# A second exponential for the f16 part, and the last scaling of the row maxima in two operations

## The chip, the cores and the metric

The kernel runs on the 8 cores of one Trainium2 chip. Each core takes one half of the queries of one of four sequences and runs the same program on its own data; the cores exchange nothing. The metric is the device time of one execution in microseconds (us), that of the slowest core.

## The reference

One transformer layer over 4 sequences of 1024 tokens of width 128, cut to its two parts:

```python
x = x + layernorm(attn(layernorm(x), wq, wk, wv, wo))     # 16 heads of 64, causal mask, softmax
x = x + layernorm(ffn(layernorm(x), w_gate, w_up, w_down)) # int weights / 127, silu(gate) * up, 384 wide
```

All inputs and the result are f32. The kernel gets near f32 accuracy out of f16 matmuls by splitting each operand into a high part (the value as f16) and a low part (the f16 of what that leaves).

## The kernel before, in words

The work of a core is a pipeline over 16 heads (h = 0 to 15). Of each head the scores are made twice. First in the layout with queries on the partitions: five banks per head (an item `("s", h, c)`, bank `s_ps`, two buffers), from which VectorE takes the maximum over keys (L980, `part_max`). From those the kernel makes one negative maximum per query, scaled by 1/64 and rounded to f16 (`neg_max`, L988 and L992). TensorE turns them into a row (item "m", L565), ScalarE copies that row into the stacked query operand `qs_all` (L832), and so the second scores come out with the maximum already subtracted.

The second scores have keys on the partitions (item `("st", h, j)`, lines L640, L642 and L643). A head's keys are packed into five slots, j = 0 to 4, of 512 columns (slot 0) or 448 columns (the others). A slot is one bank of `st_ps`, which has two; slot n goes to bank n % 2. Per slot ScalarE takes the exponential from the bank into `p_f` in f32 (function `exp`, L846) and casts that into `p_hi` in f16 (function `high`, L853). GpSimd (for most slots, L1158) or VectorE (for 13 of 80, L1000) subtracts the two to get `p_lo`. Then TensorE multiplies `p_hi` and `p_lo` with the values (items "pv", L675, L676 and L679; for the last head "slot" items, L698, which also start on parts of a slot), VectorE divides by the row sum (L1008, L1012), and the output projection adds up in `y_ps`. After the last head follow two layernorms and the feed-forward part.

All engines walk the same list `ITEMS`, written by `schedule` and at both ends, each taking what is its own; every engine runs its instructions in order, and semaphores tie them together. Between the slots stand "misc" items: the projections of later heads (kinds x, k, q, v; ScalarE makes the high part, L837, VectorE the low part, L962), the rows of maxima (m) and the transposed outputs (o). SP issues all DMAs after the start, among them those that stack the k and q of the next pairs of heads.

Around the change these orders matter:

- ScalarE is one step behind with its casts: at item st(n) it runs `exp` of slot n and then `high` of the slot before, which the variable `pending` holds.
- The first exponential of slot n raises `exp_done`, and `scores` of slot n + 2 waits for that before it writes the same bank. The cast raises `hi_done`, for which `wait_hi` waits (GpSimd, VectorE, and TensorE for the last head).
- `exp` waits for the low part of the same slot of the head before, as `p_f` has one buffer for each slot. `high` waits, from head 2 on, for all products of the head two before (`pv_done`), as `p_hi` has two.
- `row_max` ends a head's maxima with three operations of VectorE: L988 for c = 3 and again for c = 4, each on one column with its scalar operand read from `part_max` (a pointer operand), and L992 on two columns with a constant as its only operand. L992 raises `neg_max_made`.

```python
ts(neg_max[:, h % 2, k:k + 1], part_max[:, h % 2, 2 + k:3 + k], part_max[:, h % 2, k:k + 1],
   1.0 / MAX_UNIT, ALU.min, ALU.mult)                                                   # L988
ts(neg_max[:, h % 2, 2:4], part_max[:, h % 2, 4:6], 1.0 / MAX_UNIT, None, ALU.mult)     # L992
```

Of the kernel before, what the change touches and what calls it, by code (L numbers as in the profile page):

```python
# [25 lines left out]
ACT = mybir.ActivationFunctionType  # L26
# [22 lines left out]
MAX_UNIT = 64.0  # L49
# [4 lines left out]
NS = len(SLOTS)  # L54


def width(t):
    return ROWS - GROUP * t


SLOT_WIDTH = [sum(width(t) for t in ts) for ts in SLOTS]
# [154 lines left out]
def build(nc, xk, xo, wq, wk, wv, wo, wg, wu, wd, ident_in, aux_q, aux_k, key_cols, key_ones, out):  # L216
    ctx = ExitStack()

    def sb(name, shape, dt):
        return ctx.enter_context(nc.sbuf_tensor(name, shape, dt))  # L220

    def pb(name, shape):
        return ctx.enter_context(nc.psum_tensor(name, shape, F32))

    def sem(name):
        return ctx.enter_context(nc.semaphore(name))

    with ctx:
# [34 lines left out]
        p_f = sb("p_f", [P, NS, CH], F32)  # L263
        p_hi = sb("p_hi", [P, 2, CHUNKS_P, GROUP], F16)
        p_lo = sb("p_lo", [P, 2, CHUNKS_P, GROUP], F16)
        part_max = sb("part_max", [P, 2, 6], F32)
        neg_max = sb("neg_max", [P, 2, BLOCKS], F16)
# [27 lines left out]
        st_ps = pb("st_ps", [P, 2, CH])  # L295
# [21 lines left out]
        def o_blocks(h, i0, i1):  # L317
# [32 lines left out]
        s_ready, max_done, neg_max_made = (  # L350
            sem(n) for n in ("s_ready", "max_done", "neg_max_made"))
        st_ready, exp_done = sem("st_ready"), sem("exp_done")
        hi_done = sem("hi_done")
        lo_done = {e: sem(f"lo_by_{e}") for e in ("dve", "pool")}
        pv_done, recip_done, o_done, y_done = (sem(n) for n in ("pv_done", "recip_done", "o_done", "y_done"))

# [7 lines left out]
        def misc_at(*task):  # L364
            return MISC.index(task)
# [11 lines left out]
            return sum(lo_by(*divmod(n, NS)) == engine for n in range(h * NS + j + 1))  # L377

        def wait_hi(eng, h, j):
            eng.wait_ge(hi_done, h * NS + j + 1)  # L380

        def wait_lo(eng, h, j):
            eng.wait_ge(lo_done[lo_by(h, j)], slots_by(lo_by(h, j), h, j))

        def slot_part(buf, h, j):
            c0 = SLOT_START[j]
            return buf[:, h % 2, c0:c0 + SLOT_WIDTH[j] // GROUP, :].rearrange("p c g -> p (c g)")
# [412 lines left out]
        def _(act):  # L800
# [11 lines left out]
            def output_weights(g):  # L812

                act.wait_ge(w_in[3], 16)
                two = slice(2 * g, 2 * g + 2)
                nc.scalar.activation(w_hi[:, 3, two, :], w_raw[:, 3, two, :], ACT.Copy, scale=W_SCALE
                                     ).then_inc(w_out_hi, 1)

            def ffn_weights(f):

                act.wait_ge(f_in, 48)
                nc.scalar.copy(fT[:, f, :], f_int[:, f, :]).then_inc(f_cast, 1)

            def misc(kind, u, half):
                n = misc_at(kind, u, half)
                act.wait_ge(misc_filled, n + 1)
                if kind == "m":
                    if u >= 2 * K_BUFS:
                        act.wait_ge(st_ready, (u - 2 * K_BUFS + 1) * NS)
                    else:  # L830
                        act.wait_ge(spare_in[u // 2], 32)
                    nc.scalar.copy(qs[(u // 2) % K_BUFS][u % 2][HEAD:HEAD + 1, 3, :],  # L832
                                   misc_bank(n)[HEAD:HEAD + 1, :]).then_inc(misc_hi, 1)
                    return
                wait_misc_dst(act, kind, u)
                (hi, _), scale = misc_dst(kind, u, half)
                nc.scalar.activation(hi, misc_src(n, kind), ACT.Copy, scale=scale).then_inc(misc_hi, 1)  # L837
                if (kind, u, half) in STAGED:
                    nc.scalar.activation(stage(kind, u, half), misc_src(n, kind), ACT.Copy, scale=scale).then_inc(staged, 1)

            def exp(h, j):

                act.wait_ge(st_ready, h * NS + j + 1)
                if h >= 1:
                    wait_lo(act, h - 1, j)
                nc.scalar.activation(p_f[:, j, 0:SLOT_WIDTH[j]], st_ps[:, (h * NS + j) % 2, 0:SLOT_WIDTH[j]],  # L846
                                     ACT.Exp).then_inc(exp_done, 1)

            def high(h, j):
                act.wait_ge(exp_done, h * NS + j + 1)  # L850
                if h >= 2:
                    act.wait_ge(pv_done, (h - 1) * BLOCKS)
                nc.scalar.copy(slot_part(p_hi, h, j), p_f[:, j, 0:SLOT_WIDTH[j]]).then_inc(hi_done, 1)  # L853

            pending = None
            for item in ITEMS:
                if item[0] == "misc":
                    misc(*item[1:])
                elif item[0] in ("st", "end"):
                    if item in OUTPUT_WEIGHTS:  # L860
                        output_weights(OUTPUT_WEIGHTS[item])
                    if item in FFN_WEIGHTS:
                        ffn_weights(FFN_WEIGHTS[item])
                    if item[0] == "st":
                        exp(*item[1:])
                    if pending:
                        high(*pending)
                    pending = item[1:]


            act.wait_ge(const_made, 1)
            nc.scalar.activation(warm[:, :], minus_half[:, :], ACT.Silu)
# [39 lines left out]
        def _(dve):  # L912
            tt, ts, stt = nc.vector.tensor_tensor, nc.vector.tensor_scalar, nc.vector.scalar_tensor_tensor
# [58 lines left out]
            def row_max(h, c):  # L972

                n = h * NM + c
                parts, cols = MAX_BANKS[c]
                dve.wait_ge(s_ready, n + 1)
                if c == 0 and h >= 2:
                    dve.wait_ge(neg_max_made, h - 1)
                keys = parts[0][2] * P
                nc.vector.tensor_reduce(part_max[:, h % 2, cols],  # L980
                                        s_ps[:, n % 2, 0:len(parts) * keys].rearrange("p (i k) -> p i k", k=keys),
                                        AX_X, ALU.max, negate=True).then_inc(max_done, 1)
                if c == NM - 2 and h >= 2:
                    dve.wait_ge(misc_filled, misc_at("m", h - 2, 0) + 1)
                if c >= NM - 2:
                    k = c - (NM - 2)
                    dve.wait_ge(max_done, n)
                    ts(neg_max[:, h % 2, k:k + 1], part_max[:, h % 2, 2 + k:3 + k], part_max[:, h % 2, k:k + 1],  # L988
                       1.0 / MAX_UNIT, ALU.min, ALU.mult)
                if c == NM - 1:  # L990
                    dve.wait_ge(max_done, n + 1)
                    ts(neg_max[:, h % 2, 2:4], part_max[:, h % 2, 4:6], 1.0 / MAX_UNIT, None, ALU.mult  # L992
                       ).then_inc(neg_max_made, 1)

            def split(h, j):
                if lo_by(h, j) == "dve":
# [269 lines left out]
```

## Time and profile before

| what | value |
| --- | --- |
| median of 3 runs | 169.71 us (169.36 to 171.47) |
| the profiled execution, own time | 171.18 us |
| span of its slowest core (core 2) | 169.4 us |
| spans of the 8 cores | 163.7 to 169.4 us |
| TensorE busy | 146.4 us, 86% of the span |
| VectorE busy | 135.1 us, 80% |
| ScalarE busy | 127.3 us, 75% |
| GpSimd busy | 108.6 us, 64% |
| granted TensorE clock, mean | 0.967 of full speed |

Times in rows are microseconds from the start of the span of core 2, and "mean ns" is nanoseconds for one instruction. PE is TensorE (its matmuls), DVE is VectorE, ACT ScalarE, POOL GpSimd, SP the engine that issues DMAs. A row names the line of the kernel, the operation, what it writes and what it reads, and its shape as partitions x elements. Where a row of the timeline ends in brackets, its engine was idle before it for that long, until the engine named had done the operation named. Recorded durations of neighbouring instructions on ScalarE and VectorE overlap a little; what an instruction takes from its engine's time is the distance from its start to the start of the next.

### The profile page before, as it was taken

The numbers are of one execution on the slowest core, as the hardware profiler recorded it, in microseconds if no ns is written. First come the engines' busy times: TensorE is split into PE (matmuls) and PEld (weight loads), VectorE is DVE, ScalarE is ACT, GpSimd is POOL, SyncE is SP. The second block draws the span as 40 slices with busy tenths as digits, with TensorE's granted clock in tenths as the row PEclk, the third lists the DMA queues.
The fourth block names the chain that finished last, engine by engine and source line by source line (L and its number), as shares of the span: only waits on it lengthen the run. The fifth ranks groups of instructions, "written<-read, shape, count | busy, mean of one in ns | idle before, by whom it ended". The sixth has DMA issues, their size and how long they took to land.

```text
span 169.4 us, 5336 instructions; the slowest of 8 cores (163.7 to 169.4 us)
## 1 busy us (share of the span) xinstructions
PE 146.4 (86%) x1991; PEld 106.6 (63%) x1991; DVE 135.1 (80%) x323; ACT 127.3 (75%) x263; POOL 108.6 (64%) x160
## 2 busy tenths in 40 slices
PE   7579096879899999997999999999999998997940
PEld 2223062635786778686868877786888896863720
DVE  1884419989989989798789979888998865878684
ACT  4036047987799999899799989989998999541730
POOL 1450472959886898699559978967776982015161
PEclk9987959999999999999999999999999999999995
DMA  4999998670940382077009503910950000000002
GB/s 127 208 274 183 201 169 156 169 167 21 230 113 4 80 200 64 4 177 169 0 6 225 119 5 86 232 30 4 226 120 0 4 6 0 6 0 0 4 0 62
DMA packets 13178, 16.31 MB, mean 96 GB/s; under 512 B 1632, under 2 KB 9184, under 8 KB 13152
## 3 DMA queue, kind: packets, MB, share of 16 engines
q1 hardware_dynamic: 12720, 15.77, 41.5%
q8 instruction: 16, 0.26, 0.6%
q10 hardware_dynamic: 432, 0.20, 0.4%
q14 instruction: 10, 0.08, 0.2%
HBM read 5.60 MB, written 0.26 MB: 35 GB/s over the span
## 4 chain that ended last, share of the span: by engine, by line
PE 52%; DVE 15%; DMA 11%; issue 6%; POOL 6%; ACT 5%; SPq 3%; DVEq 0%; POOLq 0%; ACTq 0%
DMA w_raw<-wv 8%; PE st_ps L640 7%; PE st_ps L642 5%; POOL p_lo L1158 4%; PE s_ps L617 4%; PE o_ps L679 4%; PE o_ps L675 4%; PE o_ps L676 4%; DVE part_max L980 4%; PE s_ps L619 3%; PE misc_ps L532 3%; PE misc_ps L530 3%; PE misc_ps L531 3%; DMA ks_all<-k_lo 2%; PE misc_ps L565 2%
## 5 line engine op out<-in xcount | busy, mean ns | idle before, releaser
L1158 POOL TENSOR_TENSOR p_lo<-p_f,p_hi 128x448 f16<-128x448 f32 (+1 forms) x67 | 71.1, 1073 | 20.0 <-ACT p_hi L853 19.3
L980 DVE TENSOR_REDUCE part_max<-s_ps 128x1 f32<-128x512 f32 (+1 forms) x80 | 53.5, 681 | 9.6 <-PE s_ps L619 8.6
L846 ACT ACTIVATE p_f<-st_ps 128x448 f32<-128x448 f32 (+1 forms) x80 | 45.1, 564 | 6.0 <-PE st_ps L643 5.6
L853 ACT CAST p_hi<-p_f 128x448 f16<-128x448 f32 (+1 forms) x80 | 46.5, 584 | 0.0
L640 PE MATMUL st_ps<-qs_all,ks_all 128*128 128x512 f16 (+7 forms) x128 | 32.9, 285 | 0.8 <-ACT p_f L846 0.5
L676 PE MATMUL o_ps<-v_ext,p_hi 128*128 128x64 f16 x300 | 32.9, 193 | 0.0
L675 PE MATMUL o_ps<-v_ext,p_hi 128*128 128x65 f16 x300 | 32.9, 192 | 0.0
L679 PE MATMUL o_ps<-v_ext,p_lo 128*128 128x65 f16 x300 | 29.8, 194 | 0.0
L642 PE MATMUL st_ps<-qs_all,ks_all 65*128 65x448 f16 (+6 forms) x112 | 29.1, 274 | 0.0
L675 PEld LDWEIGHTS o_ps<-v_ext,p_hi 128*128 128x128 f16 x300 | 27.8, 98 | 1.6
L676 PEld LDWEIGHTS o_ps<-v_ext,p_hi 128*128 128x128 f16 x300 | 26.1, 97 | 1.8
L679 PEld LDWEIGHTS o_ps<-v_ext,p_lo 128*128 128x128 f16 x300 | 24.0, 97 | 0.0
L643 PE MATMUL st_ps<-qs_all,ks_all 128*128 128x64 f16 x128 | 23.5, 193 | 0.0
L617 PE MATMUL s_ps<-ks_all,qs_all 128*128 128x512 f16 (+1 forms) x64 | 20.6, 327 | 2.5 <-DVE part_max L980 1.4
L643 PEld LDWEIGHTS st_ps<-qs_all,ks_all 128*128 128x128 f16 x128 | 12.6, 98 | 5.2
L1119 POOL TENSOR_TENSOR rstd<-veps,minus_half 128x2 f32<-128x2 f32 (+1 forms) x8 | 6.4, 795 | 14.5 <-DVE veps L927 14.5
L619 PE MATMUL s_ps<-ks_all,qs_all 128*128 128x128 f16 x128 | 15.1, 221 | 0.5 <-DVE part_max L980 0.5
L640 PEld LDWEIGHTS st_ps<-qs_all,ks_all 128*128 128x128 f16 x128 | 11.9, 98 | 3.3 <-ACT p_f L846 1.0
L619 PEld LDWEIGHTS s_ps<-ks_all,qs_all 128*128 128x128 f16 x128 | 10.3, 99 | 3.0 <-DVE part_max L980 0.9
L962 DVE SCALAR_TENSOR_TENSOR v_ext<-misc_ps,v_ext 128x512 f16<-128x512 f32 x13 | 8.9, 687 | 3.8 <-ACT v_ext L837 3.8
L1147 POOL TENSOR_SCALAR w_raw<-w_raw 128x128 f32<-128x128 f32 x21 | 6.5, 309 | 8.4 <-DMA w_raw<-wv 8.4
L642 PEld LDWEIGHTS st_ps<-qs_all,ks_all 65*128 65x128 f16 x112 | 10.8, 97 | 0.9
(218 smaller groups left out, 341.3 us busy)
## 6 DMA issues: line engine op xcount, KB each, us to landing
ks_all<-k_hi SPq DMA_DIRECT2D x14, 256.0 KB, 3.5
qs_all<-q_hi SPq DMA_DIRECT2D x14, 192.0 KB, 3.4
ks_all<-k_lo SPq DMA_DIRECT2D x14, 128.0 KB, 3.2
qs_all<-aux_q SPq DMA_DIRECT2D x3, 384.0 KB, 10.5
qs_all<-q_hi SPq DMA_DIRECT2D x14, 64.0 KB, 3.5
qs_all<-q_lo SPq DMA_DIRECT2D x14, 64.0 KB, 2.0
ks_all<-aux_k SPq DMA_DIRECT2D x3, 256.0 KB, 14.1
x_sb<-xk SPq DMA_DIRECT2D x2, 256.0 KB, 4.2
```

What stands on the lines that cost most here:

```text
L617: last = mm(o[:, 0:full * P], q[:, 0, rows], k[:, 0, t0 * P:(t0 + full) * P], start=True, stop=True)
L619: last = mm(o[:, (t - t0) * P:(t - t0 + 1) * P], q[:, 1 + t % 2, rows], k[:, 1, t * P:(t + 1) * P], start=True, stop=True)
L640: mm(o, k[:, 0, key], q[:, 0, q0:ROWS], start=True, stop=False)
L642: mm(o[:, GROUP:], k[0:HEAD + 1, 1, key], q[0:HEAD + 1, 3, q1:ROWS], start=False, stop=False)
L643: last = mm(o[:, 0:GROUP], k[:, 1, key], q[:, 3, q0:q1], start=False, stop=True)
L675: mm(o, chunk(p_hi, t), value(t)[:, HEAD:2 * HEAD + 1], start=start, stop=False)
L676: mm(o[:, 0:HEAD], chunk(p_hi, t), value(t)[:, 0:HEAD], start=False, stop=False)
L679: return mm(o, chunk(p_lo, t), value(t)[:, HEAD:2 * HEAD + 1], start=False, stop=stop)
L846: nc.scalar.activation(p_f[:, j, 0:SLOT_WIDTH[j]], st_ps[:, (h * NS + j) % 2, 0:SLOT_WIDTH[j]], ACT.Exp).then_inc(exp_done, 1)
L853: nc.scalar.copy(slot_part(p_hi, h, j), p_f[:, j, 0:SLOT_WIDTH[j]]).then_inc(hi_done, 1)
L980: nc.vector.tensor_reduce(part_max[:, h % 2, cols], s_ps[:, n % 2, 0:len(parts) * keys].rearrange("p (i k) -> p i k", k=keys), AX_X, ALU.m ...
L1158: gp.tensor_tensor(slot_part(p_lo, h, j), p_f[:, j, 0:SLOT_WIDTH[j]], slot_part(p_hi, h, j), ALU.subtract).then_inc(lo_done["pool"], 1)
```

## The change

The cast from `p_f` goes. In its place ScalarE takes the exponential from the bank a second time, with an f16 result, directly after the first one and with the same input, so `pending` and the item "end" lose their meaning on ScalarE. `exp_done` is now raised by the second exponential alone; both the bank's next writer and the readers of `p_hi` wait for it. On VectorE the two-column scaling becomes two one-column operations, each with the pointer operand and the minimum that L988 has (the minimum of a value with itself).

```diff
         def wait_hi(eng, h, j):
-            eng.wait_ge(hi_done, h * NS + j + 1)
+            eng.wait_ge(exp_done, h * NS + j + 1)
...
-                nc.scalar.activation(p_f[:, j, 0:SLOT_WIDTH[j]], st_ps[:, (h * NS + j) % 2, 0:SLOT_WIDTH[j]],
-                                     ACT.Exp).then_inc(exp_done, 1)
-
-            def high(h, j):
-                act.wait_ge(exp_done, h * NS + j + 1)
+                scored = st_ps[:, (h * NS + j) % 2, 0:SLOT_WIDTH[j]]
+                nc.scalar.activation(p_f[:, j, 0:SLOT_WIDTH[j]], scored, ACT.Exp)
                 if h >= 2:
                     act.wait_ge(pv_done, (h - 1) * BLOCKS)
-                nc.scalar.copy(slot_part(p_hi, h, j), p_f[:, j, 0:SLOT_WIDTH[j]]).then_inc(hi_done, 1)
-
-            pending = None
+                nc.scalar.activation(slot_part(p_hi, h, j), scored, ACT.Exp).then_inc(exp_done, 1)
+
             for item in ITEMS:
                 if item[0] == "misc":
                     misc(*item[1:])
-                elif item[0] in ("st", "end"):
+                elif item[0] == "st":
...
-                    if item[0] == "st":
-                        exp(*item[1:])
-                    if pending:
-                        high(*pending)
-                    pending = item[1:]
-
+                    exp(*item[1:])
...
-                    ts(neg_max[:, h % 2, 2:4], part_max[:, h % 2, 4:6], 1.0 / MAX_UNIT, None, ALU.mult
-                       ).then_inc(neg_max_made, 1)
+                    for i in range(2, 4):
+                        last = ts(neg_max[:, h % 2, i:i + 1], part_max[:, h % 2, 2 + i:3 + i],
+                                  part_max[:, h % 2, 2 + i:3 + i], 1.0 / MAX_UNIT, ALU.min, ALU.mult)
+                    last.then_inc(neg_max_made, 1)
```

ScalarE at the start of head 3, before (L846 is the exponential, L853 the cast, L837 the high part of a projection):

```order
L846 ACTIVATE p_f<-st_ps 128x512 [waits lo_by_pool,st_ready]
L853 CAST p_hi<-p_f 128x448 [waits pv_done,exp_done]
L837 ACTIVATE k_hi<-misc_ps 128x512 [waits k_stacked11,k_stacked10,misc_filled]
L846 ACTIVATE p_f<-st_ps 128x448 [waits lo_by_pool,st_ready]
L853 CAST p_hi<-p_f 128x512 [waits pv_done,exp_done]
```

The same place now (L849 is the second exponential, L836 what was L837):

```order
L846 ACTIVATE p_f<-st_ps 128x512 [waits lo_by_pool,st_ready]
L849 ACTIVATE p_hi<-st_ps 128x512 [waits pv_done]
L836 ACTIVATE k_hi<-misc_ps 128x512 [waits k_stacked11,k_stacked10,misc_filled]
L846 ACTIVATE p_f<-st_ps 128x448 [waits lo_by_pool,st_ready]
L849 ACTIVATE p_hi<-st_ps 128x448 [waits pv_done]
```

The number of operations between two first exponentials is the same. What stands behind the first exponential of slot 0 (128x512) was the cast of the last slot of head 2 (128x448), and is now the f16 result of slot 0 itself.

VectorE at the end of the maxima of head 3, before (L980 is the maximum, L962 and L948 are low parts):

```order
L980 TENSOR_REDUCE part_max<-s_ps 128x1 [waits s_ready]
L988 TENSOR_SCALAR neg_max<-part_max 128x1 [waits max_done]
L992 TENSOR_SCALAR neg_max<-part_max 128x2 [waits max_done]
L962 SCALAR_TENSOR_TENSOR v_ext<-misc_ps,v_ext 128x8x64 [waits misc_hi]
L948 SCALAR_TENSOR_TENSOR w_lo<-w_raw,w_hi 128x256 [waits w_out_hi]
```

The same place now (L970 is the maximum, L978 what was L988, L983 the two new operations):

```order
L970 TENSOR_REDUCE part_max<-s_ps 128x1 [waits s_ready]
L978 TENSOR_SCALAR neg_max<-part_max 128x1 [waits max_done]
L983 TENSOR_SCALAR neg_max<-part_max 128x1 [waits max_done]
L983 TENSOR_SCALAR neg_max<-part_max 128x1
L952 SCALAR_TENSOR_TENSOR v_ext<-misc_ps,v_ext 128x8x64 [waits misc_hi]
L938 SCALAR_TENSOR_TENSOR w_lo<-w_raw,w_hi 128x256 [waits w_out_hi]
```

One instruction became two of the shape of the one ahead of them; nothing else changed its place.

## Rows read from the trace of the kernel before

**Rows 1.** Stages: us, busy (count) of PE, PEld, DVE, ACT, POOL; clock, DMA, GB/s.
```profile
90.00:105.00 15.00, 15.00 (x244) 12.12 (x241) 13.34 (x29) 14.25 (x30) 13.34 (x22) 1.00 0.42 98
129.00:145.00 16.00, 15.44 (x295) 13.10 (x294) 11.16 (x24) 15.53 (x33) 10.17 (x10) 1.00 0.01 3
```

**Rows 2.** Waits: engine, line waited for, us in total, times, longest.
```profile
PE st_ps L640 <- ACT p_f L846: 0.5, 2, 0.3
...
POOL p_lo L1158 <- ACT p_hi L853: 19.3, 28, 2.6
```

**Rows 3.** VectorE's scalings by form (busy us, mean ns, idle); L992: ns min/median/max.
```profile
L992 DVE TENSOR_SCALAR neg_max<-part_max 128x2 f16<-128x2 f32 x16 | 9.6, 602 | 0.0
...
L992 DVE TENSOR_SCALAR neg_max<-part_max x16: 168/640/1057, 26.8 to 136.2; 128x2 f16<-128x2 f32 x16
...
L988 DVE TENSOR_SCALAR neg_max<-part_max x32: 196/206/209, 26.0 to 136.1; 128x1 f16<-128x1 f32 x32
```

**Rows 4.** Timeline at the maxima of head 2: start us, us.
```profile
42.28 0.21 DVE L988 TENSOR_SCALAR neg_max<-part_max 128x1 f16<-128x1 f32 x1
42.41 1.06 DVE L992 TENSOR_SCALAR neg_max<-part_max 128x2 f16<-128x2 f32 x1
43.37 0.68 DVE L980 TENSOR_REDUCE part_max<-s_ps 128x1 f32<-128x512 f32 x1
...
42.40 1.03 POOL L1158 TENSOR_TENSOR p_lo<-p_f,p_hi 128x448 f16<-128x448 f32 x1
...
42.74 0.38 PE L617 MATMUL s_ps<-ks_all,qs_all 128*128 128x512 f16 x1
43.61 0.38 PE L565 MATMUL misc_ps<-ident,neg_max 128*128 128x128 f16 x4 [0.49 <-DVE neg_max L992]
```

**Rows 5.** Timeline at the maxima of head 0, and of head 13.
```profile
26.84 0.54 DVE L992 TENSOR_SCALAR neg_max<-part_max 128x2 f16<-128x2 f32 x1
...
27.47 0.38 PE L565 MATMUL st_ps<-ident,neg_max 128*128 128x128 f16 x4 [1.25 <-issue]
...
124.45 0.84 DVE L992 TENSOR_SCALAR neg_max<-part_max 128x2 f16<-128x2 f32 x1
125.20 0.68 DVE L962 SCALAR_TENSOR_TENSOR v_ext<-misc_ps,v_ext 128x512 f16<-128x512 f32 x1
...
125.94 0.40 PE L565 MATMUL misc_ps<-ident,neg_max 128*128 128x128 f16 x4
```

**Rows 6.** ScalarE by form: exponential and cast of 448 columns (busy us, mean ns, idle).
```profile
L853 ACT CAST p_hi<-p_f 128x448 f16<-128x448 f32 x64 | 36.5, 573 | 0.0
L846 ACT ACTIVATE p_f<-st_ps 128x448 f32<-128x448 f32 x64 | 35.5, 555 | 1.2 <-PE st_ps L643 0.9
```

**Rows 7.** Timeline, head 2: exponential of slot 2, next scores into its bank.
```profile
49.53 0.56 ACT L846 ACTIVATE p_f<-st_ps 128x448 f32<-128x448 f32 x1
...
50.83 0.24 PE L640 MATMUL st_ps<-qs_all,ks_all 128*128 128x192 f16 x1
```

**Rows 8.** Timeline, head 13: ScalarE in slots 0 and 1, TensorE's scores of slot 2.
```profile
129.37 0.60 ACT L846 ACTIVATE p_f<-st_ps 128x512 f32<-128x512 f32 x1 [0.64 <-PE st_ps L643]
129.87 0.56 ACT L853 CAST p_hi<-p_f 128x448 f16<-128x448 f32 x1
130.32 0.55 ACT L846 ACTIVATE p_f<-st_ps 128x448 f32<-128x448 f32 x1
...
130.18 0.30 PE L640 MATMUL st_ps<-qs_all,ks_all 128*128 128x320 f16 x1
```

**Rows 9.** Timeline of head 15: scores of slot 2, products of slots 0 and 4.
```profile
141.17 0.31 PE L640 MATMUL st_ps<-qs_all,ks_all 128*128 128x320 f16 x1 [0.21 <-ACT p_f L846]
...
145.17 0.41 PE L698 MATMUL s_ps<-v_ext,p_hi 128*128 128x65 f16 x8
...
146.63 0.41 PE L698 MATMUL s_ps<-v_ext,p_hi 128*128 128x65 f16 x8
...
147.08 0.29 PE L698 MATMUL s_ps<-v_ext,p_lo 128*128 128x65 f16 x4
```

More of the change, by code:

```diff
@@ L352, in build @@
         st_ready, exp_done = sem("st_ready"), sem("exp_done")
-        hi_done = sem("hi_done")
         lo_done = {e: sem(f"lo_by_{e}") for e in ("dve", "pool")}
```

## The prediction

> **What bounds the kernel now.** I read the stages first, then the waits, then single places in the timeline. In the middle of the pipeline TensorE is busy for 15.00 of 15 us; ScalarE has 14.25 there and VectorE 13.34 [rows 1]. So between about 45 and 129 us a faster VectorE or ScalarE gives nothing unless TensorE was waiting for it, and a slower one costs nothing until TensorE does. From 129 to 145 us, the last three heads, ScalarE is busy for 15.53 of 16 us beside TensorE's 15.44 [rows 1]: there the two pace each other. TensorE's whole wait for a freed score bank is 0.5 us in two places [rows 2]. GpSimd's wait for `p_hi` is long, 19.3 us [rows 2], but no wait for `p_lo` shows on TensorE in the middle, since the products of a head come a head later.
>
> **The scaling in two operations.** The one operation on two columns takes 168 to 1057 ns, 602 in the mean; L988, on one column with a pointer operand, takes 196 to 209 in all 32 cases [rows 3]. The reason stands in the timeline: L992 starts at 42.41 and ends at 43.47, and GpSimd's subtraction, which started at 42.40, ends at 43.43 [rows 4]. In head 0 it ends at 27.38 [rows 5]. I read this as VectorE's constant-operand form waiting until GpSimd's running instruction ends; L988 does not wait so. Start to start, L988 costs 0.13 us (42.28 to 42.41) and L992 0.96 (42.41 to 43.37) [rows 4]; with the same overlap of 0.10, the sixteen L992 hold VectorE for 9.6 - 1.6 = 8.0 us, and 32 new operations for 32 x 0.13 = 4.2. VectorE is relieved of 3.8 us, of which only the places count where TensorE waits:
>
> - Head 2: the row of maxima starts at 43.61, 0.14 after L992's end. The two operations end at 42.41 + 0.13 + 0.21 = 42.75, but the matmul before started at 42.74 [rows 4] and its 512 columns at the granted 2.4 GHz take 0.21, so TensorE is free at 42.95. Gain 43.61 - 42.95 = 0.66.
> - Head 0: the end moves from 27.38 to 26.84 + 0.34 = 27.18, and TensorE's row follows at 27.47 after 1.25 idle [rows 5]. Gain 0.20.
> - Head 13: the row starts at 125.94, right after the low part at 125.20 + 0.68, which followed L992 [rows 5]. L992 held VectorE from 124.45 to 125.20; two operations take 0.26. Gain between 0 and 0.49, as TensorE may run into its own earlier work; I take the middle, 0.25.
>
> Where L992 did not wait (168 at the least) the second operation adds 0.13, in no place that I count. Sum -1.11 us; bounds -0.66 (head 2 alone) and -1.35.
>
> **The second exponential.** Removed are 80 casts, 573 ns at 448 columns; added are 80 exponentials with f16 result. The trace has none of those. The nearest rows are the exponential with f32 result from the same bank, 555, and the cast, with f16 result from SBUF, 573 [rows 6]. I take them as bounds, -0.02 and 0 a slot, and price it as the cast: start to start 0.45 (129.87 to 130.32), or 0.50 for the 512 columns of slot 0 [rows 8]. ScalarE's count and order of operations between two first exponentials stay, so its own time is unchanged.
>
> What moves is the bank's release: from the end of the first exponential to that of the second, later by 0.45 to 0.50. Behind TensorE's wait stand its products, the next maxima's scores and projections, and VectorE's maxima behind those. In heads 2 to 12 there is room: the exponential of 49.53 ended at 50.09 and TensorE came to that bank at 50.83, 0.74 later [rows 7]; read the same way, that is the smallest of those 55 slots, and most lie between 1.1 and 2.2. So 0.25 is left and nothing waits. The new place of the wait for `pv_done`, between the two readings of one bank, costs nothing either: those products stand ahead of the head's scores in TensorE's own order.
>
> In head 13 the projections are gone and the room is smaller. The first exponential starts at 129.37; the second would end at 129.37 + 0.50 + 0.60 = 130.47, and TensorE came at 130.18 [rows 8]: about 0.33 late with the semaphore. In head 15 TensorE already waits for the first exponential at 141.17 [rows 9], so here the scores come 0.49 later. Against that, `p_hi` of the last slots is ready earlier, since the cast of a slot no longer stands behind the next exponential: one operation fewer, -0.45, up to the last cast. But that isn't what ends last. The products of the last head start at 145.17 and run on; five slots at (146.63 - 145.17) / 4 = 0.365 need 1.83, until 147.00, and the last low parts started at 147.08 [rows 9]. If TensorE starts them 0.49 later, the last low part starts at 145.66 + 1.83 - 0.12 = 147.37, 0.3 later; if the delay of head 13 adds to that, 0.6. I take +0.4; bounds -0.45 (ScalarE paces to the end) and +0.6.
>
> **Sum.** -1.11 + 0.4 = -0.7 us. The profiled execution took 171.18, with a span of 169.4 and 1.8 around it, so it would take 170.5. It lies 1.5 above the median, and the terms do not depend on that: from 169.71 to **169.0 us**.
>
> **Weighed against the Trainium skill.** L988, with its pointer, was never held up (209 ns at most) [rows 3]. The Trainium skill (SBUF — State Buffer, "Who interferes with whom") says that a VectorE instruction with two SBUF inputs also contends with a GpSimd instruction that reads SBUF. If a pointer operand counted as such an input, the gain of 1.11 would be lost and the sum would be 169.71 + 0.4 = 170.1; by the row it does not count. The Trainium skill (VectorE: DVE Perf Modes, "Rules for kernel authors") also advises fewer VectorE operations, whichever semaphores they carry. By that alone the pair costs 0.13 more in each of the three places, 170.5; by the row the wait of the single one is dearer.
>
> **Rivals.**
> - *The scaling gains nothing*: the pair is held like the one, or a DMA or another wait takes the place at once. For it: GpSimd is busy 13.34 of 15 us [rows 1], so a held form would nearly always meet it. Against: 32 undisturbed L988. Time 170.1, or 170.5 with a second operation at 0.13 in three places.
> - *The end gains*: ScalarE paces the last three heads alone, and one operation less there gives -0.45 in place of +0.4: 169.71 - 1.11 - 0.45 = 168.2. For it: 15.53 of 16 us busy [rows 1]. Against: TensorE's products that run on from 145.17.
> - *VectorE's whole relief counts*: 169.71 - 3.8 = 165.9, faster by over 2%. For it: VectorE's maxima free the banks of the first scores. Against: TensorE's 15.00 of 15 us.
> - *Slower, by the second exponential's price*: in the last 15 slots each 0.1 us more on ScalarE costs 1.5 us, and each bank is held as much longer. From 0.45 + 0.27 = 0.72 a slot on, 15 x 0.27 = 4.1 outweighs the 0.7 and passes 2% (3.4 us): 173.1, and at 0.75 173.5. By then the 0.74 of head 2 is used up too. Against: 555 and 573 ns.
>
> **How the numbers follow.** The forecast has 0.59, the end's gain 0.15, the scaling without gain 0.08, VectorE's whole relief 0.09, the slower case 0.09. The first three are within 2% of 169.71 (166.3 to 173.1), about what a measurement of this kernel can tell from no change: same 0.82, faster 0.09, slower 0.09. The terms' bounds give 169.71 - 1.35 - 0.45 = 167.9 to 169.71 - 0.66 + 0.6 = 169.7; the runs before spread from 169.36 to 171.47. With the case of no gain and that spread, the range is 167.2 to 170.9.
>
> **What would show it.** Right: the new VectorE operations at about 0.2 us each, never longer beside GpSimd; TensorE's row of maxima in head 2 without its 0.49 idle; the second exponential within 0.55 to 0.60; no wait of TensorE for ScalarE before head 13, some 0.3 there and at slots 2 to 4 of head 15; GpSimd's `p_lo` a slot earlier with nothing gained. Wrong: waits for `exp_done` in the middle heads, a pair of 0.4 to 1.1 us, or products of the last head that start no later than before.

## The result, and the profile after

The changed kernel takes 168.75 us in the median of 20 runs (167.05 to 170.57), beside 169.70 for the kernel before in as many runs (168.52 to 171.53): a ratio of 0.9933, with a 95% interval of 0.9906 to 0.996. That is 1.1 us of 169.71, between 0.7 and 1.6: faster, clear of noise and by less than 1%. The forecast was 0.7. A ratio, here and below, compares only executions in the faster of two states that the chip shows, so it can differ a little from the quotient of two medians, which take in all; the profiles of experiments 1 and 5 are of the slower state, but the head times read from them agree with the faster profiles of experiments 3 and 8. The new kernel's profiled execution has a span of 166.6 us on its slowest core, core 0, and 162.7 to 166.6 over the cores.

More lines have moved in the new kernel: L992 is now VectorE's `p_lo` (it was L1000), L1150 GpSimd's `p_lo`, L639, L641 and L642 the second scores, L564 the row of maxima and L697 the products of the last head. First the stages and the waits, to be set against [rows 1, 2]:

```profile
90.00:105.00 15.00, 15.00 (x242) 12.15 (x240) 14.04 (x31) 14.10 (x31) 13.33 (x22) 1.00 0.42 96
129.00:145.00 16.00, 14.79 (x314) 12.96 (x311) 10.58 (x27) 13.25 (x28) 6.60 (x7) 1.00 0.01 3
```

```profile
POOL p_lo L1150 <- ACT p_hi L849: 20.5, 32, 2.6
...
PE st_ps L639 <- ACT p_hi L849: 1.2, 4, 0.5
```

TensorE still fills the middle. (The second stretch reaches further into the program than the one of before, as this execution came to its last heads some 3 us earlier, so only the first row is compared.) TensorE's wait for a score bank grew from 0.5 us in two places to 1.2 in four, and all four lie in heads 13 to 15.

The new operations by form, ScalarE's first and then VectorE's, with the shortest, median and longest of the pair behind them [rows 3, 6]:

```profile
L849 ACT ACTIVATE p_hi<-st_ps 128x448 f16<-128x448 f32 x64 | 37.1, 579 | 0.0
L846 ACT ACTIVATE p_f<-st_ps 128x448 f32<-128x448 f32 x64 | 36.7, 574 | 1.0 <-PE st_ps L642 0.5
```

```profile
L983 DVE TENSOR_SCALAR neg_max<-part_max x32: 202/208/216, 22.9 to 133.4; 128x1 f16<-128x1 f32 x32
...
L992 DVE TENSOR_TENSOR p_lo<-p_f,p_hi x13: 614/674/1490, 33.3 to 142.9; 128x448 f16<-128x448 f32 x12, 128x512 f16<-128x512 f32 x1
```

The second exponential lasts 579 ns where the cast lasted 573. No operation of the pair was held up; the one that they replace took up to 1057. VectorE's 13 low parts, which took 607 to 691 ns before, now take up to 1490.

The place of [rows 4], the third row of maxima, in the new kernel (timeline of core 2, the core shown before; VectorE, GpSimd, TensorE):

```profile
38.54 0.20 DVE L978 TENSOR_SCALAR neg_max<-part_max 128x1 f16<-128x1 f32 x1
38.66 0.33 DVE L983 TENSOR_SCALAR neg_max<-part_max 128x1 f16<-128x1 f32 x2
38.90 0.68 DVE L970 TENSOR_REDUCE part_max<-s_ps 128x1 f32<-128x512 f32 x1
...
38.99 0.38 PE L616 MATMUL s_ps<-ks_all,qs_all 128*128 128x512 f16 x1
39.20 0.39 PE L564 MATMUL misc_ps<-ident,neg_max 128*128 128x128 f16 x4
```

The pair holds VectorE from 38.66 to 38.90, 0.24 in place of 0.96, and the row follows TensorE's own scores at their pitch of 0.21, without the idle 0.49. By itself this place doesn't show that the pair passes beside GpSimd's subtraction, since that one had ended here at 38.21. All places together do: of the pair's 32 operations, 22 or 23 on each core started with such a subtraction running, and none on any core took over 218 ns.

The tail, in the order of [rows 8, 9]: head 13 on ScalarE, TensorE's scores of slot 2 in head 13 and in head 15, and the first and last products of the last head (timeline of core 0):

```profile
126.07 0.60 ACT L846 ACTIVATE p_f<-st_ps 128x512 f32<-128x512 f32 x1 [0.56 <-PE st_ps L642]
126.56 0.59 ACT L849 ACTIVATE p_hi<-st_ps 128x512 f16<-128x512 f32 x1
127.04 0.55 ACT L846 ACTIVATE p_f<-st_ps 128x448 f32<-128x448 f32 x1
127.46 0.56 ACT L849 ACTIVATE p_hi<-st_ps 128x448 f16<-128x448 f32 x1
127.88 0.58 ACT L846 ACTIVATE p_f<-st_ps 128x448 f32<-128x448 f32 x1
...
127.21 0.31 PE L639 MATMUL st_ps<-qs_all,ks_all 128*128 128x320 f16 x1 [0.17 <-ACT p_hi L849]
...
137.53 0.60 ACT L846 ACTIVATE p_f<-st_ps 128x512 f32<-128x512 f32 x1 [0.17 <-PE st_ps L642]
...
138.67 0.31 PE L639 MATMUL st_ps<-qs_all,ks_all 128*128 128x320 f16 x1 [0.52 <-ACT p_hi L849]
...
142.56 0.41 PE L697 MATMUL s_ps<-v_ext,p_hi 128*128 128x65 f16 x8
...
144.27 0.28 PE L697 MATMUL s_ps<-v_ext,p_lo 128*128 128x65 f16 x4
```

The scores of slot 2 start 1.14 after their head's first exponential in both heads (126.07 to 127.21, 137.53 to 138.67). Before it was 0.81 in head 13 (129.37 to 130.18).

**Where the time went, by stretch.** Spans of single executions differ by more than this change, since the transfers at the start arrive at another time in each. So the table cuts every core's record at the same instructions and gives the median of the eight cores, in us; "exp(h)" is the start of the first exponential of slot 0 of head h. The last columns are four of the experiments below.

| stretch | before | after | pair alone | second exp alone | cast late | cast at once |
| --- | --- | --- | --- | --- | --- | --- |
| first row of maxima to exp(2) | 18.56 | 18.37 | 18.30 | 18.37 | 18.37 | 18.62 |
| exp(2) to exp(8) | 45.08 | 44.61 | 45.01 | 45.21 | 44.49 | 46.72 |
| exp(8) to exp(13) | 37.74 | 37.12 | 36.95 | 38.01 | 37.10 | 38.55 |
| exp(13) to the last exp | 14.80 | 14.98 | 14.79 | 14.97 | 14.63 | 16.83 |
| last exp to first product of head 15 | 0.99 | 1.52 | 0.99 | 1.52 | 0.99 | 0.66 |
| first to last product of head 15 | 2.21 | 1.99 | 2.21 | 1.99 | 2.21 | 1.99 |

From the end of the last product to the last operation of an engine follow 19.72 us in all six. In heads 4, 6 and 12 TensorE waits on some cores for stacked keys to land (the DMA that writes `ks_all`), for up to 0.9 us, and on which cores differs between executions; this stands in rows two and three, and in the first row as a few cores that are up to 4.7 longer. The heads of the next table have no such wait. They repeat to 0.02 us on nearly all cores and show the change clearest (exp(h) to exp(h+1), medians):

| kernel | head 2 | odd heads 3 to 11 | head 13 | head 14 |
| --- | --- | --- | --- | --- |
| before | 6.95 | 7.16 to 7.19 | 5.32 | 5.81 |
| after | 6.71 | 7.08 to 7.10 | 5.49 | 5.97 |
| pair alone | 6.95 | 7.08 to 7.19 | 5.32 | 5.81 |
| second exp alone | 6.71 | 7.08 to 7.10 | 5.49 | 5.97 |
| cast late | 6.70 | 7.08 to 7.10 | 5.15 | 5.81 |
| cast at once | 7.32 | 7.50 to 7.92 | 6.04 | 6.52 |
| low parts on GpSimd | 7.00 | 7.08 to 7.10 | 5.49 | 5.97 |

### The profile page after: what moved, and what is told of

The parts are those of the page before. It is cut to its first block, busy times and chain, and to the rows that moved or that the text cites. A ratio compares the mean times of both kernels' runs of the same rounds, so it can differ in the third digit from the quotient of the medians.

```text
span 166.6 us, 5282 instructions; the slowest of 8 cores (162.7 to 166.6 us)
## 1 busy us (share of the span) xinstructions
PE 147.1 (88%) x1991; PEld 107.1 (64%) x1991; DVE 134.8 (81%) x339; ACT 125.8 (76%) x263; POOL 107.8 (65%) x160
## 4 chain that ended last, share of the span: by engine, by line
PE 56%; DMA 13%; ACT 9%; DVE 8%; issue 6%; SPq 4%; POOL 2%; DVEq 0%; POOLq 0%; ACTq 0%
DMA w_raw<-wv 7%; PE st_ps L639 7%; DMA ks_all<-k_lo 6%; PE s_ps L616 5%; PE st_ps L641 5%; PE o_ps L678 5%; PE o_ps L674 4%; PE o_ps L675 4%; PE misc_ps L531 3%; PE misc_ps L530 3%; PE misc_ps L529 3%; ACT p_hi L849 3%; PE s_ps L618 3%; PE misc_ps L523 2%; PE st_ps L642 2%
## 5 line engine op out<-in xcount | busy, mean ns | idle before, releaser
L1150 POOL TENSOR_TENSOR p_lo<-p_f,p_hi 128x448 f16<-128x448 f32 (+1 forms) x67 | 70.6, 1064 | 20.9 <-ACT p_hi L849 20.5
L970 DVE TENSOR_REDUCE part_max<-s_ps 128x1 f32<-128x512 f32 (+1 forms) x80 | 53.9, 682 | 5.3 <-PE s_ps L616 2.8
L846 ACT ACTIVATE p_f<-st_ps 128x448 f32<-128x448 f32 (+1 forms) x80 | 46.3, 579 | 5.9 <-PE st_ps L642 5.1
L849 ACT ACTIVATE p_hi<-st_ps 128x448 f16<-128x448 f32 (+1 forms) x80 | 46.6, 582 | 0.0
L639 PE MATMUL st_ps<-qs_all,ks_all 128*128 128x512 f16 (+7 forms) x128 | 33.2, 287 | 1.4 <-ACT p_hi L849 1.2
L641 PE MATMUL st_ps<-qs_all,ks_all 65*128 65x448 f16 (+6 forms) x112 | 29.3, 275 | 0.0
L642 PE MATMUL st_ps<-qs_all,ks_all 128*128 128x64 f16 x128 | 23.5, 193 | 0.0
L642 PEld LDWEIGHTS st_ps<-qs_all,ks_all 128*128 128x128 f16 x128 | 12.6, 99 | 5.4 <-issue 0.2
L639 PEld LDWEIGHTS st_ps<-qs_all,ks_all 128*128 128x128 f16 x128 | 11.9, 98 | 4.2 <-ACT p_hi L849 1.8
L992 DVE TENSOR_TENSOR p_lo<-p_f,p_hi 128x448 f16<-128x448 f32 (+1 forms) x13 | 11.1, 853 | 1.7 <-ACT p_hi L849 1.7
L641 PEld LDWEIGHTS st_ps<-qs_all,ks_all 65*128 65x128 f16 x112 | 10.9, 97 | 1.1 <-issue 0.3
```

The costliest lines, as they stand in the source:

```text
L639: mm(o, k[:, 0, key], q[:, 0, q0:ROWS], start=True, stop=False)
L641: mm(o[:, GROUP:], k[0:HEAD + 1, 1, key], q[0:HEAD + 1, 3, q1:ROWS], start=False, stop=False)
L642: last = mm(o[:, 0:GROUP], k[:, 1, key], q[:, 3, q0:q1], start=False, stop=True)
L846: nc.scalar.activation(p_f[:, j, 0:SLOT_WIDTH[j]], scored, ACT.Exp)
L849: nc.scalar.activation(slot_part(p_hi, h, j), scored, ACT.Exp).then_inc(exp_done, 1)
L970: nc.vector.tensor_reduce(part_max[:, h % 2, cols], s_ps[:, n % 2, 0:len(parts) * keys].rearrange("p (i k) -> p i k", k=keys), AX_X, ALU.m ...
```

## The experiments

**1. The pair alone** (the kernel before with only VectorE's part of the diff).

> The kernel before with the two pointer operations alone; the casts stay as they were, one slot behind. My theory (the pair brings all of the gain, the second exponential only costs at the end): 0.9 to 1.3 us under before, so 168.4 to 168.8 and 0.3 to 0.5 under the changed kernel; no instruction of the pair over 0.22 us; head 1 takes 8.8 to 8.9 on every core where four cores took 9.45; from the exponential of head 13 to the last one 14.8 as before, not 15.0; the first product of the last head 0.99 after the last exponential, not 1.52. Rival (the middle heads got faster through the earlier f16 part): heads 2 to 12 as slow as before (6.95 in head 2, 7.16 in the odd ones) and the whole within 0.3 us of before.

Measured: 168.70 (12 runs) beside 169.81, ratio 0.9942 (0.9906 to 0.9977), so -1.0 us. In the kernel before, four cores need 18.23 to 18.24 us from the first row of maxima to exp(2) and the other four 18.88 to 18.89; with the pair alone 18.30 to 18.31 on five of them (the other three are longer, by 0.3 to 4.7). Where L992 was held, the pair saves 0.6; where it was not, the second operation costs 0.06. The tail is that of the kernel before in every stretch. That it would be 0.3 to 0.5 under the change is not shown: the two ratios (0.9942 and 0.9933) can't be told apart, and the stretches add up to 0.3 less.

**2. The second exponential alone** (ScalarE's part of the diff and `wait_hi`; the two-column scaling is kept, here as L982).

> The kernel before with the second exponential alone; the scaling stays one operation on two columns with a constant. My theory: 0.3 to 0.6 us over before; waits of TensorE for the second exponential of 0.33 in heads 13 and 14 and of 0.68 and 0.47 in head 15; heads 2 to 12 as before; the two-column scaling again up to 1.0 us beside GpSimd. Rival (the earlier f16 part gains in the middle): 0.3 us or more under before, with head 2 at 6.7 and the odd heads at 7.09.

Measured: 169.80 (12 runs) beside 169.81, ratio 0.9984 (0.9938 to 1.003). By itself it moves the time by nothing that can be told, but not because it does nothing. The tail gets 0.48 longer (three last rows of the stretches), which was forecast. Head 2 gets 0.24 shorter and the odd heads some 0.07 each, which was not. And since `p_hi` is ready earlier, GpSimd's subtractions meet VectorE's scaling elsewhere (timeline of core 2: the third row of maxima, then that of head 11):

```profile
39.28 0.18 DVE L982 TENSOR_SCALAR neg_max<-part_max 128x2 f16<-128x2 f32 x1
...
104.46 0.98 DVE L982 TENSOR_SCALAR neg_max<-part_max 128x2 f16<-128x2 f32 x1
...
105.56 0.38 PE L616 MATMUL s_ps<-ks_all,qs_all 128*128 128x512 f16 x1
106.09 0.40 PE L564 MATMUL misc_ps<-ident,neg_max 128*128 128x128 f16 x4 [0.15 <-DVE v_ext L952]
```

At the third row, where the kernel before was held on four cores, L982 takes 164 to 330 ns on seven of the eight (974 on the eighth). At the row of head 11 it takes 979 to 999 on all eight, TensorE starts that row 0.17 to 0.32 late, and head 10 takes 8.00 in the median, beside 7.66 before and 7.69 in the change. So either edit by itself takes the hold, or most of it, from the place of [rows 4]. With the second exponential in place, the pair gains nothing in the stretch to exp(2) (18.37 with it and without), and 0.3 us in head 10.

**3 and 4. What holds L992: the constant operand or the two columns?** The kernel before differs from the pair in both. One experiment has two one-column operations with a constant, the other one operation on two columns with a pointer (to a column of 1e30, so that the minimum changes nothing):

```diff
+                    for i in range(2, 4):
+                        last = ts(neg_max[:, h % 2, i:i + 1], part_max[:, h % 2, 2 + i:3 + i],
+                                  1.0 / MAX_UNIT, None, ALU.mult)
```

```diff
+            gp.memset(large[:, :], 1e30)
...
+                    ts(neg_max[:, h % 2, 2:4], part_max[:, h % 2, 4:6], large[:, 0:1], 1.0 / MAX_UNIT, ALU.min,
+                       ALU.mult).then_inc(neg_max_made, 1)
```

> The kernel before with two one-column operations that have the constant alone, no pointer. If one column by itself escapes GpSimd (my reading is open on this): 32 operations of 0.17 to 0.21 us, never longer, and the time of the pair alone. If the missing pointer is what makes the operation wait: one of the two, or both, last 0.3 to 1.1 us beside GpSimd in most heads.

> The kernel before with one operation on two columns whose first scalar is a pointer to a column of 1e30 (minimum with it, then times the constant), so the same result from one operation with a pointer. If the pointer is what lets an operation pass beside GpSimd: 16 operations of 0.20 to 0.22 us. If the two columns are what makes it wait: 0.17 to 1.06 us, mean about 0.6, as before. If a pointer counts as a second SBUF input: waits even where the pair had none.

Shortest, median and longest of the scaling's operations, first of the two constant ones, then of the one with a pointer:

```profile
L993 DVE TENSOR_SCALAR neg_max<-part_max x32: 144/147/154, 22.9 to 133.5; 128x1 f16<-128x1 f32 x32
```

```profile
L995 DVE TENSOR_SCALAR neg_max<-part_max,large x16: 229/786/1177, 23.2 to 132.8; 128x2 f16<-128x2 f32 x16
```

And the pointer form at the third row of maxima (timeline, GpSimd, VectorE, TensorE):

```profile
39.42 1.03 POOL L1162 TENSOR_TENSOR p_lo<-p_f,p_hi 128x448 f16<-128x448 f32 x1
39.42 1.06 DVE L995 TENSOR_SCALAR neg_max<-part_max,large 128x2 f16<-128x2 f32 x1
...
40.62 0.38 PE L566 MATMUL misc_ps<-ident,neg_max 128*128 128x128 f16 x4 [0.49 <-DVE neg_max L995]
```

With one column the constant form is never held: 156 ns at most on any core, though 17 to 20 of its 32 operations started with a subtraction of GpSimd's running. With two columns the pointer form is held just as L992 was, until GpSimd's subtraction ends, and TensorE has its 0.49 back. So the columns decide, and the pointer with its minimum only adds some 0.06 us (147 to 208 in the median). The times, 168.40 and 170.04, are one run each and show nothing by themselves, as 23 runs of the kernel before spread from 168.17 to 174.99. The Trainium skill (VectorE: DVE Perf Modes, "Mode 2×_2P — use both read ports for one tensor" and "What auto-detection actually checks") says that an operation with a single source uses both of VectorE's SBUF ports when source and result lie in SBUF and their outermost non-unit dimensions are even or equal; SBUF — State Buffer, "Who interferes with whom", says that the second port is shared with GpSimd under an exclusive lock. Two columns are such a dimension. That one column has none is how it is read here, and with that reading the two runs agree with it.

**5. The cast back in the last three heads.** The pair, the second exponential in heads 0 to 12, and the old, late cast from head 13 on:

```diff
+CAST_FROM = 13
...
+                first = nc.scalar.activation(p_f[:, j, 0:SLOT_WIDTH[j]], scored, ACT.Exp)
+                if h >= CAST_FROM:
+                    first.then_inc(exp_done, 1)
+                    return
...
+                    pending = item[1:] if item[1] >= CAST_FROM else None
```

> The changed kernel with the cast, one slot behind, in heads 13 to 15 alone; heads 0 to 12 keep the second exponential, the pair stays. My theory (the end loses 0.5 us to the later release of the banks, and nothing else is lost): from the exponential of head 13 to the last one 14.8 instead of 15.0, first product of the last head 0.99 after the last exponential instead of 1.52, last product 2.21 after that instead of 1.99; head 2 stays at 6.71, and the whole is 0.4 to 0.5 under the changed kernel, 168.2 to 168.3. Rival (the delay at the end comes from elsewhere, or the later casts give it back): heads 13 to 15 within 0.1 us of the changed kernel.

Measured: 167.74 (8 runs) beside 170.02, ratio 0.988 (0.9834 to 0.9926). It has the lowest median of the versions that ran more than once and beats the kernel before. That it beats the change is not shown by the times, as the intervals overlap (0.9906 to 0.996 for the change). By stretch it differs from the change where it should: the tail is back at 0.99 and 2.21, head 14 at 5.81, and head 13 takes 5.15, 0.17 less than before the change, since no cast of head 12 stands behind its first exponential any more. From exp(13) to the end of the last product it takes 17.83, against 18.49 in the change and 18.00 before.

**6. The cast at once, without a second exponential.** The pair, and each cast straight behind its own exponential. The bank is released by the first exponential, as before the change, and `p_hi` of a slot no longer waits for the next slot's exponential:

```diff
                     if item[0] == "st":
                         exp(*item[1:])
-                    if pending:
-                        high(*pending)
-                    pending = item[1:]
+                        high(*item[1:])
```

> The kernel before with the pair, and with each cast directly behind its own exponential instead of one slot later; the bank is still released by the first exponential. This separates the two things that the second exponential does: the f16 part is early, and the bank is not held. If the earlier f16 part alone makes head 2 faster, through GpSimd's subtraction running a slot earlier: head 2 at 6.7, VectorE's subtractions of the middle heads at 1.0 to 1.5 us as in the changed kernel. If the end's loss is the bank's: heads 13 and 14 and the first product of the last head not later than before by more than what the cast's wait for its exponential adds, which I put at 0.1 a slot, 1.5 us over the last 15 slots. If that wait is dearer than the 0.45 that the bank is held longer, heads 13 to 15 take 2 us or more longer than before.

Measured: 174.55 in one run, beside 170.02. By the stretches it is 4.0 us above the kernel before and 5.1 above the pair alone. From exp(13) on it costs 1.5 more than before (19.48 beside 18.00), just what was put for the last 15 slots. The rest, 2.45 in heads 2 to 12, was not expected. Head 2 takes 7.32, so this run can't say what the earlier `p_hi` does there. ScalarE in head 15 (timeline of core 0):

```profile
141.65 0.54 ACT L846 ACTIVATE p_f<-st_ps 128x448 f32<-128x448 f32 x1
142.22 0.57 ACT L853 CAST p_hi<-p_f 128x448 f16<-128x448 f32 x1
142.69 0.54 ACT L846 ACTIVATE p_f<-st_ps 128x448 f32<-128x448 f32 x1
```

```profile
90.00:105.00 15.00, 14.67 (x227) 11.49 (x223) 13.49 (x29) 14.59 (x29) 12.31 (x19) 1.00 0.37 90
```

The cast starts 0.57 after its exponential (141.65 to 142.22), when that one has ended. In the change the second exponential starts 0.42 after the first (127.04 to 127.46), and the next slot's first 0.42 after that (127.46 to 127.88), as neighbours that don't need each other overlap. A slot costs ScalarE 1.04 here and 0.84 in the change. The middle stage (the second view: one row of stages of core 1, columns as in [rows 1]) is no longer TensorE's alone, which is busy for 14.67 of 15 us beside ScalarE's 14.59, and the odd heads take 0.4 to 0.8 more than in the change. So what makes the early `p_hi` cheap in the change is that the second exponential reads the bank and not the first one's result.

**7. The middle low parts moved to GpSimd** (the change, with VectorE's slots of the even heads 0 to 10 given to GpSimd):

```diff
-DVE_LO = {(h, 2) for h in range(0, 11, 2)} | {(HEADS - 2, j) for j in (2, 3)} | {(HEADS - 1, j) for j in range(NS)}
+DVE_LO = {(HEADS - 2, j) for j in (2, 3)} | {(HEADS - 1, j) for j in range(NS)}
```

> The changed kernel with the low parts of slot 2 in heads 0, 2, 4, 6, 8 and 10 on GpSimd instead of VectorE, where they took 0.61 us before the change and 0.6 to 1.5 after it. If VectorE's held subtractions cost time in the changed kernel: the even heads 2 to 10 faster by 0.1 to 0.4 us each. If TensorE hides them, as my theory has it: those heads within 0.05 us, or slower where GpSimd, with 1.05 us more in each of the six heads, comes late.

Measured: 170.43 in one run, and by stretch no gain from taking six low parts off VectorE, which spends 4.4 us on `p_lo` in place of 11.1 (3.7 in six of 448 columns, 0.7 in one of 512): odd heads and tail are those of the change, and heads 8 and 10 are within 0.02. But head 2 goes back from 6.71 to 7.00 in the median, and this shows where the 0.24 of experiment 2 comes from. In head 2 VectorE makes a low part of weights (`w_lo`, two SBUF inputs, 407 ns when nothing disturbs it) between the row of maxima and the next head's maxima. Its place in four kernels (timeline; VectorE's `w_lo`, GpSimd's `p_lo`, and TensorE's scores that wait for the next maximum). Before:

```profile
50.20 0.86 DVE L948 SCALAR_TENSOR_TENSOR w_lo<-w_raw,w_hi 128x256 f16<-128x256 f32 x1
49.62 2.33 POOL L1158 TENSOR_TENSOR p_lo<-p_f,p_hi 128x512 f16<-128x512 f32 x2
51.71 0.28 PE L617 MATMUL s_ps<-ks_all,qs_all 128*128 128x256 f16 x1 [0.32 <-DVE part_max L980]
```

The pair alone:

```profile
45.65 0.94 DVE L948 SCALAR_TENSOR_TENSOR w_lo<-w_raw,w_hi 128x256 f16<-128x256 f32 x1
45.15 2.33 POOL L1160 TENSOR_TENSOR p_lo<-p_f,p_hi 128x512 f16<-128x512 f32 x2
47.25 0.28 PE L617 MATMUL s_ps<-ks_all,qs_all 128*128 128x256 f16 x1 [0.32 <-DVE part_max L980]
```

The change, core 2:

```profile
45.74 0.67 DVE L938 SCALAR_TENSOR_TENSOR w_lo<-w_raw,w_hi 128x256 f16<-128x256 f32 x1
45.09 1.04 POOL L1150 TENSOR_TENSOR p_lo<-p_f,p_hi 128x448 f16<-128x448 f32 x1
47.07 0.28 PE L616 MATMUL s_ps<-ks_all,qs_all 128*128 128x256 f16 x1
```

The low parts on GpSimd:

```profile
45.48 1.01 DVE L938 SCALAR_TENSOR_TENSOR w_lo<-w_raw,w_hi 128x256 f16<-128x256 f32 x1
45.17 1.04 POOL L1150 TENSOR_TENSOR p_lo<-p_f,p_hi 128x448 f16<-128x448 f32 x1
47.15 0.28 PE L616 MATMUL s_ps<-ks_all,qs_all 128*128 128x256 f16 x1 [0.42 <-DVE part_max L970]
```

In the first two kernels the GpSimd operation that counts is the first of the two in its row, and ends at 50.77 and 46.31 by its own record. Then `w_lo` ends 0.28 after it in each kernel: 51.06 after 50.77, 46.59 after 46.31, 46.41 after 46.13, 46.49 after 46.21. (So it does on 79 of the 80 cores of the ten kernels; on the other no subtraction was running.) Where VectorE comes earlier it only waits longer (0.94 in place of 0.86: the pair's gain of that head is eaten). In the change GpSimd runs a slot earlier, because `p_hi` is ready earlier; the operation in the way ends earlier against VectorE, and TensorE's wait of 0.32 falls to 0.09 and less. With GpSimd's added slots it is back, at 0.42. The cores of this one run agree: on five `w_lo` takes 0.96 to 1.01 and head 2 takes 7.00 to 7.05; on the other three, where GpSimd ended earlier against it, 0.67 and 6.70.

**8. The constant pair on top of experiment 5** (the pair with a constant in place of the pointer and the minimum):

```diff
-                                  part_max[:, h % 2, 2 + i:3 + i], 1.0 / MAX_UNIT, ALU.min, ALU.mult)
+                                  1.0 / MAX_UNIT, None, ALU.mult)
```

> The kernel of the late casts with the two one-column operations on the constant alone, which took 0.15 us each in place of 0.21. Expected: 0.05 to 0.2 us under the kernel with late casts, from head 0 and 1 alone; against before 1.3 to 1.7 us, 168.1 to 168.4. If the pointer form's 0.06 us are hidden everywhere: the same as the late casts.

Measured: 168.57 (12 runs) beside 170.02, ratio 0.9919 (0.9878 to 0.996). The operations take 141 to 155 ns in place of 203 to 218, and the stretch to exp(2) 18.18 in place of 18.37, but the intervals of experiments 5 and 8 overlap. Whether the whole gains the 0.05 to 0.2 that was expected stays open.

## Why the prediction was right, and where its steps were not

- **What bounds the kernel.** It held: the middle is TensorE's, and VectorE's relief counted only where TensorE waited. VectorE's low parts became 2.9 us dearer in sum (13 took 8.2 before, 7.5 and 0.7 by form, and take 11.1), and with the same 13 on VectorE or six of them gone (experiment 7) the odd heads and the tail are the same.
- **The reading of L992 failed.** The prediction took the constant operand for what waits for GpSimd, because L988, with its pointer, does not. Experiments 3 and 4 show that L988 is free because it has one column. That the forecast did not suffer is luck, as the pair has both; another edit with this reading (a pointer on two columns) would have gained nothing.
- **Head 2's row, -0.66.** Right where L992 was held: from the second to the third row of maxima core 2 needs 7.89 us (31.31 to 39.20), and before 8.48 (35.13 to 43.61), which is -0.59; with the pair alone 18.30 in place of 18.88 to the next cut. But only four of eight cores were held there. On the others the stretch grows by 0.06 with the pair alone and by 0.13 in the change. And the second exponential alone frees seven of the eight cores too (experiment 2), so in the change this term is not the pair's alone.
- **Head 0, -0.20, and head 13's row, -0.25.** The idle before the first row was 1.14 to 1.75 over the cores (1.25 in [rows 5]) and is 0.97 on seven and 1.05 on one. Head 13's row came 0.26 late on three cores, and head 12 took 7.84 there; with the pair alone it takes 7.57 on seven cores. On the other five cores of before, stacked keys came 0.70 to 0.92 late, which hides the row. So both terms are real and of the right size or more, the second on a part of the cores.
- **The sum of the pair**, -1.11 (-0.66 to -1.35): measured alone -1.0 (-1.6 to -0.4).
- **The second exponential's price.** 579 ns for a cast of 573; ScalarE's last four slots of head 15 take 3.51 (137.53 to 141.04), where they took 3.67 before. Slightly cheaper than priced.
- **The release of the banks.** In heads 2 to 12 nothing waits, as forecast: in head 2 the second exponential of slot 2 ends at 46.06 (45.46 and 0.60 long) and TensorE comes at 46.43, 0.37 later, where 0.25 was forecast. In head 13 the scores come 0.33 later (1.14 after the first exponential, was 0.81), as forecast; in head 15 0.48 later (1.14, was 0.66), forecast 0.49.
- **The end, +0.4** (-0.45 to +0.6): +0.49. Its parts are not quite those of the prediction: head 13 +0.17, head 14 +0.16 (not counted by itself), and in head 15 the last low part starts 6.74 after the first exponential, before 6.57, so +0.17 and not 0.3.
- **"Nothing gained" by the earlier `p_hi` failed.** Head 2 gains 0.24, through GpSimd's place against `w_lo`. This is the step by which the prediction was too small: both edits move the meetings of VectorE and GpSimd, and it priced only those of L992. The five odd heads gain some 0.07 each, 0.35 in sum, with either part alone. (Head 7 shows it only together with head 8, 14.72 before and 14.65 in the change and in both parts: with the pair alone ScalarE starts exp(8) 0.1 later against TensorE.) In the kernel before, the rows of maxima of heads 4, 6, 8, 10 and 12, which stand in the odd heads' stretches, came 0.05 to 0.06 late on all eight cores, behind an L992 of 0.84 and the low part after it (timeline of core 2, head 4):

```profile
56.22 0.84 DVE L992 TENSOR_SCALAR neg_max<-part_max 128x2 f16<-128x2 f32 x1
...
57.43 0.38 PE L617 MATMUL s_ps<-ks_all,qs_all 128*128 128x512 f16 x1
57.70 0.40 PE L565 MATMUL misc_ps<-ident,neg_max 128*128 128x128 f16 x4
```

The row starts 0.27 after the scores ahead of it, where the pitch is 0.21, and it starts at 0.21 in the change and in both parts. This is the wait that the prediction counted in head 13 and nowhere else. What the heads with late keys add or take can't be told from their scatter.

- **So the total is right in part by luck.** The largest term, head 2's row, was true on half of the cores and that of head 13 on three. Some 0.6 us that was not counted, in head 2 and the odd heads, stands in their place.
- **The rivals.** That the scaling gains nothing falls with experiment 1; that the end gains falls with the tail's +0.49; VectorE's whole relief falls with experiment 7, where 6.7 us less of its work gave nothing in the odd heads and the tail. The slower case, a dearer ScalarE slot, did not occur here, but experiment 6 shows how dear it is: with a slot at 1.04, where two operations of 0.45 stood before, the stretches lost 4.0 us. The prediction priced this rival by the last 15 slots alone. These lost 1.5, but heads 2 to 12 lost 2.45, so ScalarE has less room in the middle than the rival allowed it.

## What to carry to other kernels

Where a small operation of VectorE is long beside GpSimd, vary its shape and its operands one at a time before naming the cause; a second column cost up to 0.9 us here, a pointer 0.06. Where one engine holds up another, an edit to either moves their meetings, so test each part of a change both with the other part and without it: head 10 shows the pair's gain only beside the second exponential. Two results of one input cost ScalarE 0.84 us here when both read that input, and 1.04 when the second read the first's result. A change that holds a buffer longer costs time only in a stage with no slack, so look whether the old form can stay in that stage alone, as in experiment 5.

## What the runs showed that was not expected

- A scaling of two columns (128x2) was held for up to 1177 ns with a pointer and 1128 with a constant, and one of a single column never over 218, over all cores of the ten kernels.
- VectorE's operation with two SBUF inputs (`w_lo` of head 2) ended 0.28 us after GpSimd's running subtraction, whenever it had started, on 79 of 80 cores. The Trainium skill (SBUF — State Buffer, "Who interferes with whom") has this pair of a two-input operation and GpSimd among those that lock each other out; these ends agree with it.
- On ScalarE a cast that reads the result of the operation ahead of it started 0.57 us after that one's start, an independent one 0.42 to 0.45.
